# Reloading the experts' results behind the scatters of the tiles that hold tokens, with one batch of eight summed on GpSimd

## The chip, the cores and the metric

The kernel runs on one core of a Trainium2 chip. The metric is the device time of one execution in microseconds, the median of several runs. An execution has a span (from its first to its last instruction on the core) and a little time around it.

## What is computed

One layer of a transformer in float32, on 8 sequences of 512 tokens with 128 features: attention with 8 query heads and one key and value head, then a layer of 9 experts of which each token uses two. The second part, cut to what matters here:

```python
logits = jnp.einsum('bsh,he->bse', x, Wr)
probs = jax.nn.softmax(logits, axis=-1)
topk_w, topk_idx = jax.lax.top_k(probs, TOP_K)          # TOP_K = 2 of 9 experts
topk_w = topk_w / jnp.sum(topk_w, axis=-1, keepdims=True)
...
gate = jax.nn.silu(jnp.einsum('th,ehi->tei', xf, Wg))
hidden = gate * jnp.einsum('th,ehi->tei', xf, Wu)
out = jnp.einsum('tei,eih,te->th', hidden, Wd, cw)
...
x = x + attention(layernorm(x)); x = x + experts(layernorm(x))
```

The router's counts on the reference's inputs (pairs of a token and an expert): 820, 916, 753, 1231, 909, 838, 1009, 953 and 763 for experts 0 to 8, together 8192.

## The kernel before

**Attention and dispatch.** Eight batches of 512 tokens go through attention one after the other. VectorE adds the attention's output to x in `x_all`, which stays in SBUF for the whole kernel (`x_all[:, b*T:(b+1)*T]` is batch b). Each token's normalised row is scattered twice by GpSimd (line 416) into `xs_dram`, in a region for each expert.

**Expert tiles.** The rows of an expert are worked off in tiles of 128. The number of tiles with tokens depends on the counts and lies between 64 and 72; the program always runs `TILES` = 72, in four rounds of `NB` = 16 (`ROUNDS` = 4) and one of `REST` = 8. Tiles behind the last one with tokens read pad rows and write their results to pad rows behind the 8192 real ones. VectorE works out which tile belongs to which expert in two goes: the first `EARLY` = 24 tiles from the counts of six batches, the other 48 (`expert_tiles(False)`, `late_rise`, `tile_experts`, `tile_skips`, `tile_rows`) during round 0; `cum[:, E-1]` is then the number of tiles with tokens among these 48. A tile is loaded by SyncE (line 358), transposed, multiplied with the gate and up weights and with the down weights by TensorE (lines 809, 532, 533, 536, 824, 835), scaled by ScalarE into `ys` (line 1015), and its 128 rows are scattered by GpSimd to `y_dram` (line 508, `results`), each row to the place of its token and choice. Tile slot i has a semaphore `y_out[i]`, which stands at 16 times the number of scatters that slot has finished.

**The end.** SyncE waits for all scatters, slot by slot (line 388), then issues one load for each batch, 512 KB (line 391), from `y_dram` into `y_in[b]`: two results for each token. VectorE adds both to `x_all` (lines 1433 and 1434), and SyncE stores the batch in `out` (line 396) as its sum is done, in the order 0 to 7. The eight `y_in` are carved from memory of earlier stages: `vw13` (two), `pr` (two), `kT_in`, `qT_in` and `wd_sb` (two). `pr` also holds `ys`, `hid` and `hidT` of the expert tiles, and `wd_sb` is their down weights, so these four can be written only when the last tile is done.

The order on every engine is that of the program; DMAs issued by SyncE run on one queue (q1), the scatters of GpSimd on another (q0), both on the same 16 DMA engines.

Of the kernel before, what the change touches and what calls it, by code (L numbers as in the profile page):

```python
# [30 lines left out]
BF16, I32 = mybir.dt.bfloat16, mybir.dt.int32  # L31
ALU = mybir.AluOpType
# [3 lines left out]
B, T, D = 8, 512, 128  # L36
H = 8
QT = T // 128
NTOK = B * T
NT = NTOK // 128  # L40
E, I, TOPK = 9, 352, 2
# [10 lines left out]
TILES = -(-(TOPK * NTOK // 128 + E - 1) // NX) * NX  # L52
# [6 lines left out]
NB = 2 * NX  # L59
ROUNDS = TILES // NB  # L60
REST = TILES - ROUNDS * NB
assert REST == NX


FULL = -(-(TOPK * (B - 2) * T - E * 127) // 128)
EARLY = 3 * NX
# [18 lines left out]
C_J = C_LE + E * E  # L85
# [33 lines left out]
def block_kernel(nc, x, wq, bq, wkv, bkv, wo, wr, wg, wu, wd, consts, dest, positions, out):  # L119
    ctx = ExitStack()  # L120
    with ctx:
        def sb(name, shape, dt=F32):
            return ctx.enter_context(nc.sbuf_tensor(name, shape, dt))

        def sem(name):
            return ctx.enter_context(nc.semaphore(name))

        xs_dram = nc.dram_tensor("xs_dram", (XS_ROWS, ROW), F32, kind="Internal").ap()
        y_dram = nc.dram_tensor("y_dram", (Y_ROWS, D), F32, kind="Internal").ap()


        cst = sb("cst", [128, C_END])
# [14 lines left out]
        wd_sb = sb("wd_sb", [128, E, IC, D])  # L147
# [5 lines left out]
        x_all = sb("x_all", [128, NT * D])  # L153
# [14 lines left out]
        vw13 = sb("vw13", [128, QT - 1, H * D])  # L168
# [11 lines left out]
        oT = sb("oT", [128, T])  # L180


        payload = sb("payload", [128, QT, TOPK, ROW])
# [19 lines left out]
        padrows = sb("padrows", [128, E, ROW])  # L203
# [6 lines left out]
        cum = sb("cum", [128, E])  # L210
# [6 lines left out]
        row_tab = sb("row_tab", [128, TILES], I32)  # L217
        e_tab = sb("e_tab", [128, TILES], I32)
        fill_i = sb("fill_i", [128, E], I32)

        pr_flat = pr[:, :, :].rearrange("p a n -> p (a n)")
        p13_flat = pT13[:, :, :].rearrange("p a n -> p (a n)")

        def carve(flat, shapes):
            at, views = 0, []
            for a, n in shapes:
                v = flat[:, at:at + a * n]
                views.append(v.rearrange("p (a n) -> p a n", n=n) if a > 1 else v)  # L230
                at += a * n
            return views
# [7 lines left out]
        done = xn[:, :, :].rearrange("p t n -> p (t n)")  # L240
# [4 lines left out]
        wo_in = vw13[:, 2, :]  # L245
        wvT, wo_sum = carve(p13_flat, [(1, D), (1, H * D // 2)])

        y_in = [vw13[:, 0, :], vw13[:, 1, :]] + carve(pr_flat, [(1, 2 * T), (1, 2 * T)])
        y_in += [w[:, :, :].rearrange("p a n -> p (a n)") for w in (kT_in, qT_in)]
        y_in += carve(wd_sb[:, :, :, :].rearrange("p e c n -> p (e c n)"), [(1, 2 * T), (1, 2 * T)])  # L250

        bank = [ctx.enter_context(nc.psum_tensor(f"bank{i}", [128, 512], F32)) for i in range(8)]

# [47 lines left out]
        m_xT = sem("m_xT"); m_g = sem("m_g"); m_u = sem("m_u"); m_hT = sem("m_hT"); m_y = sem("m_y")  # L301
        m_xTc = sem("m_xTc"); m_sg = sem("m_sg"); m_hid = sem("m_hid"); m_hTc = sem("m_hTc"); m_ys = sem("m_ys")
        y_ld = [sem(f"y_ld{i}") for i in range(B)]
        dve_fin = sem("dve_fin"); out_st = sem("out_st")


        LD_B, LD_O = 16 * 3, 16 * 3
# [10 lines left out]
        @block.sync  # L318
        def _(sp):
            xv = x.rearrange("b (t p) d -> p (b t) d", p=128)  # L320
            xs3 = x_all[:, :].rearrange("p (t d) -> p t d", d=D)
            sp.dma_start(xs3[:, 0:QT, :], xv[:, 0:QT, :]).then_inc(ld_x0, 16)
            sp.dma_start(ident, consts[:, C_ID:C_ID + 128]).then_inc(ld_id, 16)
            for dst, src in ((bkv_sb[:, :], bkv), (pe_sb[:, :], positions), (bq_sb[:, :], bq)):
                sp.dma_start(dst, src).then_inc(ld_b, 16)
            sp.dma_start(cst[:, C_MASK:C_END], consts[:, C_MASK:C_END]).then_inc(ld_c, 16)
            for dst, src in ((wo_in.rearrange("p (h n) -> p h n", n=D), wo.rearrange("(h p) n -> p h n", p=D)),
                             (wr_sb[:, :], wr), (dst0[:, :], dest)):
                sp.dma_start(dst, src).then_inc(ld_o, 16)
            for b in range(1, B):  # L330
                sp.dma_start(xs3[:, b * QT:(b + 1) * QT, :], xv[:, b * QT:(b + 1) * QT, :]).then_inc(ld_x, 16)
            for e in range(E):
                if e == 2:
                    sp.wait_ge(pad_ready, 1)
                    sp.dma_start(xs_dram[E * CAP:XS_ROWS, :].rearrange("(m p) r -> p m r", p=128),
                                 sparerows).then_inc(pad_out, 16)
                if e > 1:
                    sp.wait_ge(pool_gu, e - 1)
                for k, w in enumerate((wg, wu)):
                    sp.dma_start(wgu_in[:, e % 2, k * I:(k + 1) * I], w[e, :, :]).then_inc(ld_gu[e % 2], 16)  # L340
            for c in range(IC):
                n = min(128, I - c * 128)
                if n < 128:
                    sp.wait_ge(wd_zero, 1)
                sp.dma_start(wd_sb[0:n, :, c, :],
                             wd[:, c * 128:c * 128 + n, :].rearrange("e i n -> i e n")).then_inc(ld_moe, 16)

            sp.wait_ge(dve_tab, 1)

            def table_entries(table, at, n, limit):  # L350
                return nc.values_load_multi_w_load_instructions(
                    table[0:1, bass.ds(at, n)], engines=(mybir.EngineType.SP,), min_val=0, max_val=limit,
                    skip_runtime_bounds_check_because="made of counts of tokens")[1]

            def load_tile(g, i, row):
                if not (isinstance(g, int) and g == 0):
                    sp.wait_ge(y_out[i], g * 16)
                sp.dma_start(xs[i], xs_dram[bass.ds(row, 128), :]).then_inc(xs_in[i], 16)

            def load_tiles(g, start, n):  # L360
                rows = []
                for i in range(start, start + n, 4):
                    rows += table_entries(row_tab, g * NB + i, 4, XS_ROWS - 128)
                for i in range(n):
                    load_tile(g, start + i, rows[i])

            sp.wait_ge(rows_free, B - 1)
            load_tiles(0, 0, NX)
            load_tiles(0, NX, NX)

            sp.wait_ge(dve_tab, 2)
            for n in range(0, E, 3):
                ends = table_entries(fill_i, n, 3, (E - 1) * CAP + NTOK)
                for i in range(3):
                    sp.dma_start(xs_dram[bass.ds(ends[i], 128), :], padrows[:, n + i, :]).then_inc(fill_out, 16)
            load_tiles(1, 0, NX)
            sp.wait_ge(dve_tab, 3)
            sp.wait_ge(pad_out, 16)
            sp.wait_ge(fill_out, 16 * E)
            sp.wait_ge(xs_out, 16 * SCATTERS * B)  # L380
            load_tiles(1, NX, NX)
            with sp.Fori(2, ROUNDS) as g:
                load_tiles(g, 0, NX)
                load_tiles(g, NX, NX)
            load_tiles(ROUNDS, 0, NX)

            for i in range(NB):
                sp.wait_ge(y_out[i], 16 * (ROUNDS + (1 if i < REST else 0)))
            for b in range(B):
                lo = b * T * TOPK  # L390
                sp.dma_start(y_in[b].rearrange("p (t d) -> p t d", d=D),
                             y_dram[lo:lo + T * TOPK, :].rearrange("(p t) d -> p t d", p=128)).then_inc(y_ld[b], 16)
            ov = out.rearrange("b (t p) d -> p (b t) d", p=128)
            for b in range(B):
                sp.wait_ge(dve_fin, b + 1)
                sp.dma_start(ov[:, b * QT:(b + 1) * QT, :], xs3[:, b * QT:(b + 1) * QT, :]).then_inc(out_st, 16)
            sp.wait_ge(out_st, 16 * B)


        @block.gpsimd  # L400
        def _(pool):
# [102 lines left out]
            def results(g, i):  # L504
                pool.wait_ge(m_ys, g * NB + i + 1)
                if not isinstance(g, int):
                    passed(pool)
                pool.indirect_dma_start(  # L508
                    y_dram[:, :], bass.IndirectOffsetOnAxis(ap=xs[i][:, D:D + 1].bitcast(I32), axis=0),
                    ys[:, i % NX, :], None).then_inc(y_out[i], 16)  # L510
# [11 lines left out]
                    results(g, i)  # L522
            for i in range(REST):
                results(ROUNDS, i)


        @block.tensor
# [516 lines left out]
        def _(dve):  # L1044
# [4 lines left out]
            def link(ins):  # L1049
                count["n"] += 1  # L1050
                ins.then_inc(dve_step, 1)
                dve.wait_ge(dve_step, count["base"] + count["n"])
# [202 lines left out]

            def late_rise():

                link(dve.tensor_tensor(rise[:, :], taken[:, 0:E], taken[:, 1:E + 1], ALU.subtract))
                link(dve.tensor_tensor(rise[:, :], rise[:, :], ntile[:, :], ALU.add))

# [166 lines left out]
            m_hidden_t(ROUNDS, REST - 1)  # L1427


            for b in range(B):  # L1430
                dve.wait_ge(y_ld[b], 16)
                xb = x_all[:, b * T:(b + 1) * T]
                link(dve.tensor_tensor(xb, xb, y_in[b][:, 0:T], ALU.add))
                dve.tensor_tensor(xb, xb, y_in[b][:, T:2 * T], ALU.add).then_inc(dve_fin, 1)


INPUTS = ("L0_attn_x", "L0_attn_Wq", "L0_attn_bq", "L0_attn_Wkv", "L0_attn_bkv", "L0_attn_Wo",
# [21 lines left out]
```

## Time and profile before

| | us |
|---|---|
| median of 3 runs | 653.42 (652.19 to 654.42) |
| profiled execution, device time | 654.11 |
| profiled execution, span | 652.3 |
| TensorE busy | 599.8 (92%) |
| VectorE busy | 453.7 (70%) |
| ScalarE busy | 399.7 (61%) |
| GpSimd busy | 413.2 (63%) |

All times of a trace are microseconds from the start of the span. The profile is of one execution; a share of busy time is a mean over stages with different limits. A wait is put down to what ended last before the waiting instruction went on. For DMAs the rows give the time of the issue on SyncE's or GpSimd's queue and, apart from that, the time from the issue to the landing.

### The profile page before, as it was taken

The page shows a single profiled execution, that of the slowest core. Times are in us where ns is not written, and L with a number is a line of the kernel's source. Part 1 is how long each engine was busy: PE and PEld are TensorE (multiplying, and loading weights), DVE is VectorE, ACT ScalarE, POOL GpSimd, SP SyncE. Part 2 cuts the span into 40 slices and gives each one's busy share as a digit, 9 for nine tenths or more (in the row PEclk, how much of TensorE's full clock was granted, in tenths as well). Part 3 has the DMA queues.
Part 4 walks back from the last instruction along what each step waited for, and adds up shares of the span by engine and source line. Part 5 has one row for each costly group of instructions (what it writes and reads, how often), then busy time and mean ns, then how long its engine had stood idle before and what let it go on. Part 6 is the DMA issues. An engine that isn't in the chain of part 4 may idle for free.

```text
span 652.3 us, 13780 instructions
## 1 busy us (share of the span) xinstructions
PE 599.8 (92%) x3787; PEld 520.7 (80%) x3788; DVE 453.7 (70%) x1432; ACT 399.7 (61%) x1095; POOL 413.2 (63%) x503
## 2 busy tenths in 40 slices
PE   7899899999989999998999999999999999999940
PEld 6688788778867878886887888778799999999940
DVE  5768676876857687776678677887579666656626
ACT  3877676677666767765776777577644444444420
POOL 4998964697469459746855874785555744435430
PEclk9999999999999999998999999999999999999995
DMA  9221400000000000000000000002012331222129
GB/s 268 82 68 45 122 2 2 10 26 1 2 18 17 1 5 29 0 2 14 21 1 1 29 4 1 13 21 67 17 38 80 93 96 57 65 60 63 36 90 321
DMA packets 34859, 30.78 MB, mean 47 GB/s; under 512 B 4880, under 2 KB 31216, under 8 KB 34800
## 3 DMA queue, kind: packets, MB, share of 16 engines
q1 hardware_dynamic: 30160, 20.51, 11.3%
q0 software_dynamic: 4352, 8.99, 4.1%
q10 hardware_dynamic: 288, 0.66, 0.3%
q8 instruction: 18, 0.29, 0.2%
q14 instruction: 41, 0.34, 0.2%
HBM read 17.93 MB, written 12.21 MB: 46 GB/s over the span
## 4 chain that ended last, share of the span: by engine, by line
PE 54%; POOL 17%; DVE 11%; issue 9%; DMA 3%; ACT 3%; SPq 2%; DVEq 0%; POOLq 0%; ACTq 0%
PE bank L532 8%; PE bank L536 8%; PE bank L533 8%; POOL xs_dram L416 7%; PE bank L835 6%; PE bank L640 6%; POOL pr L438 5%; PE bank L661 3%; PE bank L824 3%; POOL qT L431 2%; PE bank L665 2%; POOL qT L429 2%; DMA wd_sb<-y_dram 2%; DVE pr L1119 1%; PE bank L658 1%
## 5 line engine op out<-in xcount | busy, mean ns | idle before, releaser
L919 ACT ACTIVATE pr<-pr,nmax 128x128 f32<-128x128 f32 (+3 forms) x256 | 141.8, 555 | 102.4 <-DVE nmax L1119 101.9
L438 POOL TENSOR_TENSOR pr<-pr,rinv 128x128 f32<-128x128 f32 (+2 forms) x192 | 115.2, 629 | 45.4 <-DVE rinv L1126 45.0
L1119 DVE CUSTOM_DVE_ANT_0 pr<-bank,cst 128x128 f32<-128x128 f32 (+3 forms) x256 | 114.0, 488 | 4.1 <-PE bank L536 1.0
L640 PEld LDWEIGHTS bank<-cst,pr 128*128 128x128 f32 x640 | 75.7, 141 | 40.3 <-issue 11.5
L640 PE MATMUL bank<-cst,pr 128*128 128x128 f32 x640 | 91.6, 274 | 9.6 <-POOL pr L438 6.8
L1107 DVE SCALAR_TENSOR_TENSOR qT_in<-bank,bq_sb,pe_sb 128x512 f32<-128x512 f32 x64 | 48.0, 749 | 62.5 <-PE bank L536 55.4
L431 POOL TENSOR_TENSOR qT<-qT_in,qT 128x512 fp32r<-128x512 f32 x64 | 82.0, 1282 | 5.2
L429 POOL CAST qT<-qT_in 128x512 fp32r<-128x512 f32 x64 | 39.7, 620 | 71.1 <-DVE qT_in L1107 70.5
L416 POOL DMA_INDIRECT xs_dram<-payload,slot x64 | 63.7, 995 | 17.7 <-issue 14.5
L532 PE MATMUL bank<-kT,qT 128*128 128x256 f32 (+2 forms) x192 | 70.0, 364 | 0.8 <-POOL qT L431 0.8
L933 ACT COPY pT<-bank 128x384 f32<-128x384 f32 x128 | 59.3, 479 | 18.3 <-PE bank L640 18.1
L533 PE MATMUL bank<-kT,qT 128*128 128x256 f32 (+2 forms) x192 | 64.9, 338 | 0.0
L536 PE MATMUL bank<-kT,qT 128*128 128x256 f32 (+2 forms) x192 | 64.8, 338 | 0.0
L508 POOL DMA_INDIRECT y_dram<-pr,wgu_in x40 | 38.4, 960 | 36.6 <-ACT pr L1015 33.7
L835 PE MATMUL bank<-wd_sb,pr 128*128 x432 | 60.2, 276 | 0.6 <-ACT pr L1015 0.6
L835 PEld LDWEIGHTS bank<-wd_sb,pr 128*128 128x128 f32 x432 | 53.9, 192 | 0.8 <-issue 0.8
L532 PE MATMUL bank<-wgu_sb,xsT 128*128 x144 | 53.2, 369 | 0.8 <-issue 0.8
L508 POOL DMA_INDIRECT y_dram<-pr,xs x32 | 30.6, 957 | 34.5 <-ACT pr L1015 32.9
L926 ACT ACTIVATE pr<-pr,rinv 128x512 f32<-128x512 f32 x64 | 46.5, 727 | 8.8 <-DVE rinv L1126 8.8
L661 PE MATMUL bank<-pT,vw 128*128 128x384 f32 x128 | 51.7, 485 | 0.0
L1371 DVE TENSOR_TENSOR pr<-pT,bank 128x352 f32<-128x352 f32 x72 | 37.4, 520 | 20.1 <-ACT pT L1006 16.9
L1130 DVE TENSOR_TENSOR pTl<-bank,pTh 128x512 fp32r<-128x512 f32 x64 | 43.5, 680 | 10.4 <-ACT pTh L933 10.1
(181 smaller groups left out, 1517.6 us busy)
## 6 DMA issues: line engine op xcount, KB each, us to landing
wgu_in<-xs_dram SPq DMA_DIRECT2D x40, 65.0 KB, 1.8
xs<-xs_dram SPq DMA_DIRECT2D x32, 65.0 KB, 1.8
x_all<-L_attn_x SPq DMA_DIRECT2D x8, 256.0 KB, 5.4
out<-x_all SPq DMA_DIRECT2D x8, 256.0 KB, 6.3
wgu_in<-L_ffn_Wg SPq DMA_DIRECT2D x9, 176.0 KB, 2.4
wgu_in<-L_ffn_Wu SPq DMA_DIRECT2D x9, 176.0 KB, 2.5
wd_sb<-L_ffn_Wd SPq DMA_DIRECT2D x2, 576.0 KB, 6.6
xs_dram<-payload,slot POOLq DMA_INDIRECT x64
```

The source lines that it names most:

```text
L416: pool.indirect_dma_start(xs_dram[:, :], bass.IndirectOffsetOnAxis(ap=slot[:, k, t:t + 1], axis=0), payload[:, t, k, :], None).then_inc(xs ...
L431: pool.tensor_tensor(qT[1][:, h % 2, :], qT_in[:, h % 2, :], qT[0][:, h % 2, :].bitcast(F32), ALU.subtract).then_inc(pool_ql, 1)
L438: pool.tensor_tensor(p, p, rinv[:, h % 2, qt:qt + 1].broadcast_to((128, (qt + 1) * 128)), ALU.mult).then_inc(pool_pn, 1)
L508: pool.indirect_dma_start(y_dram[:, :], bass.IndirectOffsetOnAxis(ap=xs[i][:, D:D + 1].bitcast(I32), axis=0), ys[:, i % NX, :], None).then ...
L532: pe.matmul(out, w[0], x[0], start=True, stop=False)
L533: pe.matmul(out, w[1], x[0], start=False, stop=False)
L536: return pe.matmul(out, w[0], x[1], start=False, stop=True)
L640: last = pe.transpose(t_bank[j][:, n * 128:(n + 1) * 128], pr[:, h % 2, PR[qt] + kt * 128:PR[qt] + (kt + 1) * 128], ident)
L661: pe.matmul(o_bank[:, 128:T], vw13[:, 0, w], pT13[:, h % 2, 0:384], start=False, stop=False)
L835: last = pe.matmul(bank[7][:, 0:D], hidT[:, i % 2, c * 128:(c + 1) * 128], wd_flat[:, bass.ds(e * (IC * D) + c * D, D)], start=(c == 0), s ...
L919: act.activation(p, p, ACT.Exp, bias=nmax[:, h % 2, qt:qt + 1], scale=-1.0, accum_out=rsum[:, h % 2, qt:qt + 1]).then_inc(act_p, 1)
L1119: dve.tensor_tensor_reduce(out=pr[:, h % 2, PR[qt]:PR[qt + 1]], in0=s_bank[qt], in1=cst[:, C_MASK + T - w:C_MASK + T], scale=-SCALE, scala ...
```

## The change

It does four things.

- SyncE loads, for each of the eight slots of the last round, a count from `landed_i`: 80 (five scatters) where the slot's last tile holds tokens, 64 (four scatters) where it doesn't. It waits for these counts before the reloads, and for 80 on all eight at the very end of the program. VectorE works out `landed_i` with two operations in `late_rise`.
- The eight `y_in` are other memory: the three parts of `vw13`, `kT_in`, `qT_in`, `payload`, `padrows`, and for batch 7 the pair `done` (`xn`) and `oT`, which is loaded in two halves (one for each of the two results).
- GpSimd sums batch 4, behind its last scatter; VectorE sums the other seven.
- The stores are issued in the order 0, 1, 2, 3, 5, 4, 6, 7.

```diff
+POOL_SUMS = (4,)
+DVE_SUMS = (0, 1, 2, 3, 5, 6, 7)
+STORE_ORDER = (0, 1, 2, 3, 5, 4, 6, 7)
...
+        landed = sb("landed", [128, REST])
+        landed_i = sb("landed_i", [128, REST], I32)
...
-        y_in = [vw13[:, 0, :], vw13[:, 1, :]] + carve(pr_flat, [(1, 2 * T), (1, 2 * T)])
+        y_in = [vw13[:, kt, :] for kt in range(QT - 1)]
         y_in += [w[:, :, :].rearrange("p a n -> p (a n)") for w in (kT_in, qT_in)]
-        y_in += carve(wd_sb[:, :, :, :].rearrange("p e c n -> p (e c n)"), [(1, 2 * T), (1, 2 * T)])
+        y_in += [payload[:, :, :, :].rearrange("p t k r -> p (t k r)")[:, 0:2 * T],
+                 padrows[:, :, :].rearrange("p e r -> p (e r)")[:, 0:2 * T]]
+        y_in = [(f, (f[:, 0:T], f[:, T:2 * T])) for f in y_in] + [(None, (done, oT[:, :]))]
...
+            ends = [sp.value_load(landed_i[0:1, i:i + 1], min_val=16 * ROUNDS, max_val=16 * (ROUNDS + 1))
+                    for i in range(REST)]
             for i in range(NB):
-                sp.wait_ge(y_out[i], 16 * (ROUNDS + (1 if i < REST else 0)))
+                sp.wait_ge(y_out[i], ends[i] if i < REST else 16 * ROUNDS)
             for b in range(B):
                 lo = b * T * TOPK
-                sp.dma_start(y_in[b].rearrange("p (t d) -> p t d", d=D),
-                             y_dram[lo:lo + T * TOPK, :].rearrange("(p t) d -> p t d", p=128)).then_inc(y_ld[b], 16)
+                rows = y_dram[lo:lo + T * TOPK, :].rearrange("(p t) d -> p t d", p=128)
+                whole, halves = y_in[b]
+                if whole is not None:
+                    sp.dma_start(whole.rearrange("p (t d) -> p t d", d=D), rows).then_inc(y_ld[b], 16)
+                else:
+                    for k in range(TOPK):
+                        sp.dma_start(halves[k].rearrange("p (t d) -> p t d", d=D),
+                                     rows[:, k * QT:(k + 1) * QT, :]).then_inc(y_ld[b], 16)
             ov = out.rearrange("b (t p) d -> p (b t) d", p=128)
-            for b in range(B):
-                sp.wait_ge(dve_fin, b + 1)
+            for b in STORE_ORDER:
+                if b in POOL_SUMS:
+                    sp.wait_ge(pool_fin, POOL_SUMS.index(b) + 1)
+                else:
+                    sp.wait_ge(dve_fin, DVE_SUMS.index(b) + 1)
                 sp.dma_start(ov[:, b * QT:(b + 1) * QT, :], xs3[:, b * QT:(b + 1) * QT, :]).then_inc(out_st, 16)
+            for i in range(REST):
+                sp.wait_ge(y_out[i], 16 * (ROUNDS + 1))
             sp.wait_ge(out_st, 16 * B)
...
+            for n, b in enumerate(POOL_SUMS):
+                pool.wait_ge(y_ld[b], 16 * (1 if y_in[b][0] is not None else TOPK))
+                xb = x_all[:, b * T:(b + 1) * T]
+                pool.tensor_tensor(xb, xb, y_in[b][1][0], ALU.add).then_inc(pool_half, 1)
+                pool.wait_ge(pool_half, n + 1)
+                pool.tensor_tensor(xb, xb, y_in[b][1][1], ALU.add).then_inc(pool_fin, 1)
...
             def late_rise():
+                link(dve.tensor_scalar(landed[:, :], cst[:, C_J + ROUNDS * NB - EARLY:C_J + TILES - EARLY],
+                                       cum[:, E - 1:E], 16.0, ALU.is_lt, ALU.mult))
+                dve.tensor_scalar(landed_i[:, :], landed[:, :], 16.0 * ROUNDS, None, ALU.add)
...
-            for b in range(B):
-                dve.wait_ge(y_ld[b], 16)
+            for b in DVE_SUMS:
+                dve.wait_ge(y_ld[b], 16 * (1 if y_in[b][0] is not None else TOPK))
                 xb = x_all[:, b * T:(b + 1) * T]
-                link(dve.tensor_tensor(xb, xb, y_in[b][:, 0:T], ALU.add))
-                dve.tensor_tensor(xb, xb, y_in[b][:, T:2 * T], ALU.add).then_inc(dve_fin, 1)
+                link(dve.tensor_tensor(xb, xb, y_in[b][1][0], ALU.add))
+                dve.tensor_tensor(xb, xb, y_in[b][1][1], ALU.add).then_inc(dve_fin, 1)
```

## Rows read from the trace of the kernel before

**Rows 1.** The page: busy tenths in 40 slices of the span.

```profile
PE   7899899999989999998999999999999999999940
...
DMA  9221400000000000000000000002012331222129
```

**Rows 2.** The chain that ended last, 620 to 653: start, us, what.

```profile
629.21 2.22 DMA y_dram<-pr,wgu_in
...
631.58 0.03 issue
631.64 0.03 issue
...
631.86 0.33 SPq L391
...
635.22 10.54 DMA wd_sb<-y_dram
```

**Rows 3.** The waits of SyncE's queue, 560 to 653: total, times, longest.

```profile
SPq L388 <- DMA y_dram<-pr,wgu_in: 29.3, 1, 29.3
```

**Rows 4.** The order of time: start us, us, what [idle before <- what ended it].

```profile
622.13 0.95 POOL L508 DMA_INDIRECT y_dram<-pr,wgu_in  x1 [1.12 <-ACT pr L1015]
...
625.02 0.55 DVE L1377 COPY pr<-bank 128x384 f32<-128x384 f32 x1
...
635.38 0.69 DVE L1433 TENSOR_TENSOR x_all<-x_all,vw 128x512 f32<-128x512 f32 x1 [8.55 <-DMA vw<-y_dram]
636.11 0.69 DVE L1434 TENSOR_TENSOR x_all<-x_all,vw 128x512 f32<-128x512 f32 x1
636.72 0.69 DVE L1433 TENSOR_TENSOR x_all<-x_all,vw 128x512 f32<-128x512 f32 x1
...
645.78 0.69 DVE L1433 TENSOR_TENSOR x_all<-x_all,wd_sb 128x512 f32<-128x512 f32 x1 [0.16 <-DMA wd_sb<-y_dram]
646.51 0.69 DVE L1434 TENSOR_TENSOR x_all<-x_all,wd_sb 128x512 f32<-128x512 f32 x1
```

**Rows 5.** Stretches: busy us of each engine, then TensorE's clock, DMA share, GB/s.

```profile
624.00:626.00 2.00, 1.75 (x15) 1.57 (x14) 0.99 (x2) 0.83 (x2) 0.95 (x1) 1.00 0.10 33
...
634.00:635.00 1.00, 0.00 (x0) 0.00 (x0) 0.00 (x0) 0.00 (x0) 0.00 (x0) 0.50 0.99 401
...
649.00:650.00 1.00, 0.00 (x0) 0.00 (x0) 0.00 (x0) 0.00 (x0) 0.00 (x0) 0.50 1.15 346
```

**Rows 6.** Line 391, all; line 396, last issue (ns) and landing; line 396, all.

```profile
DMA to landing us min/median/max: 3.5/7.2/10.5
L396 SPq DMA_DIRECT2D out<-x_all x1: 557/557/557, 647.7 to 647.7; - x1
DMA to landing us min/median/max: 4.2/4.2/4.2
DMA to landing us min/median/max: 3.7/6.3/9.0
```

**Rows 7.** Lines 431, 1094, 1210: ns min/median/max; then 407 us in order of time.

```profile
L431 POOL TENSOR_TENSOR qT<-qT_in,qT x64: 1263/1282/1298, 13.7 to 454.8; 128x512 fp32r<-128x512 f32 x64
L1094 DVE TENSOR_TENSOR kT<-kT_in,kT x8: 693/1709/1712, 12.4 to 407.3; 128x512 fp32r<-128x512 f32 x8
L1210 DVE TENSOR_SCALAR cnt<-cnt x1: 1964/1964/1964, 416.6 to 416.6; 128x9 f32<-128x9 f32 x1
...
407.20 1.27 POOL L431 TENSOR_TENSOR qT<-qT_in,qT 128x512 fp32r<-128x512 f32 x1
407.31 1.71 DVE L1094 TENSOR_TENSOR kT<-kT_in,kT 128x512 fp32r<-128x512 f32 x1 [0.20 <-ACT kT L895]
```

**Rows 8.** The order of time in round 0, 498 to 505.

```profile
498.70 0.16 DVE L1258 TENSOR_TENSOR rise<-taken 128x9 f32<-128x9 f32 x1
...
501.66 0.29 DVE L1381 TENSOR_TENSOR xsT<-bank,xsT 128x128 fp32r<-128x128 f32 x1
...
502.32 0.41 PE L532 MATMUL bank<-wgu_sb,xsT 128*128 x1
```

More of the change, by code:

```diff
@@ L62 @@
 assert REST == NX
+assert ROUNDS * NB * 128 <= TOPK * NTOK
+POOL_SUMS = (4,)
+DVE_SUMS = (0, 1, 2, 3, 5, 6, 7)
+STORE_ORDER = (0, 1, 2, 3, 5, 4, 6, 7)
 FULL = -(-(TOPK * (B - 2) * T - E * 127) // 128)
@@ L303, in block_kernel @@
         y_ld = [sem(f"y_ld{i}") for i in range(B)]
-        dve_fin = sem("dve_fin"); out_st = sem("out_st")
+        dve_fin = sem("dve_fin"); pool_half = sem("pool_half"); pool_fin = sem("pool_fin"); out_st = sem("out_st")
         LD_B, LD_O = 16 * 3, 16 * 3
```

## The prediction, made before the changed kernel was run

> **What bounds the kernel now.** I read the page first, then the chain of waits, then the order of time at the end. TensorE is busy 92% of the span, and the page's tenths show it at 9 in nearly every slice until the last two [rows 1]; the last slice has TensorE and ScalarE at 0 while the DMA row stands at 9. So there are two regimes: about 630 us set by TensorE, then a tail that the DMA engines fill. The diff touches the first regime only with a few small instructions and rebuilds the second, so the tail is where the number comes from.
>
> The chain of waits in the tail [rows 2] reads: the scatter of the last tile is issued by GpSimd at 629.21 and lands 2.22 us later (631.43); SyncE steps through its waits; it issues eight reloads from 631.86 on; the last reload lands 10.54 us after 635.22, at 645.76; VectorE's two adds for batch 7 end at 647.20; the last store is issued at 647.66 and lands 4.2 us later, at 651.9 [rows 6]; the span ends at 652.3. SyncE had waited 29.3 us at line 388 [rows 3], so nothing else keeps it.
>
> In the tail the 16 DMA engines are full: share 0.99 at 634 to 635, 1.15 at 649 to 650 [rows 5], with about 400 GB/s while it reads and 346 GB/s while it writes. 4.19 MB of reloads at 0.40 to 0.42 MB/us are 10.2 us, 2.10 MB of stores at 0.346 are 6.1 us: 16.3 us of transfers in the 17.7 us between 632.6 and 650.3. VectorE is nearly balanced with that: 0.72 + 0.61 us per batch from start to start [rows 4], and waits only 0.16 us before batch 7 [rows 4].
>
> **The shortened wait (term 1).** The change waits for the scatters of the tiles of the last round that hold tokens, and for the others only up to the round before. How many hold tokens follows from the reference's router on its inputs: the nine experts get 820, 916, 753, 1231, 909, 838, 1009, 953 and 763 rows, in tiles of 128 that is 7+8+6+10+8+7+8+8+6 = 68. The last round has tiles 64 to 71, so 64 to 67 are waited for and 68 to 71 are not. The closest count is 763 against 768, so 68 is firm. Tile 71's scatter is issued at 629.21 [rows 2], tile 67's at 622.13 [rows 4]: 7.08 us earlier. With the same 2.22 us it lands at 624.35. SyncE then has twelve further waits instead of eight, at 0.06 us each by the spacing in the chain [rows 2]: +0.25 us. A wait on a loaded register may cost more than one on a constant; no row shows one here, the bounds are 0 and 0.3 us for each of the four that stand behind tile 67's; I take 0, since they are otherwise the same step. First reload issued at 625.03 instead of 631.86: **6.83 us earlier**. The eight loads of counts into registers stand ahead of the wait and are covered by its 29.3 us, of which 22 remain.
>
> The engines still have to do tiles 68 to 71. VectorE's last piece of tile work starts at 625.02 and takes 0.55 us [rows 4], ends at 625.6; the first reload lands at 625.03 + 3.5 = 628.5 [rows 6]. So VectorE is free for the sums and no bound moves to it. The last scatter lands at 631.4, well before the end, which alone now waits for it. The new reload targets are memory that the experts do not use, so nothing of the tile work waits for a reload or the other way round; without them this overlap would not exist, and they cost nothing by themselves.
>
> **Company in the DMA stream (term 2).** The scatters of tiles 69, 70 and 71 now run beside the reloads. At 624 to 626 us the DMA share is 0.10 for one such scatter in 2 us [rows 5], that is 0.2 us of all engines: 3 x 0.2 = 0.6 us. Batch 7 is loaded in two halves, with runs of 2 KB instead of 4 KB: at the stores' rate of 346 GB/s [rows 5] instead of 410 its 0.52 MB would take 0.24 us more, at the same rate 0; I take 0.1. **-0.7 us**, bounds 0 and 1.0. Its extra issue (eight issues start within 3.36 us, 631.86 to 635.22 [rows 2], so 0.48 each) ends before the first store is due.
>
> **GpSimd's batch (term 3).** Batch 4 costs GpSimd two adds of 512 columns. The nearest row is line 431, the same operation on two inputs in SBUF: 1282 ns [rows 7], so 2.6 us with the semaphore between them, against 1.33 us that it takes off VectorE. But the two engines disturb each other. Line 1094, a VectorE operation of two SBUF inputs, takes 693 ns when GpSimd is elsewhere and 1709 ns in the median; at 407.31 it starts 0.11 us behind a GpSimd add of 1.27 us and ends 0.55 us after that one [rows 7]. So it waited for the whole of the other instruction. The sums are of just that kind.
> The Trainium skill says the same (SBUF — State Buffer, "Who interferes with whom"): a VectorE instruction with two SBUF inputs and a GpSimd instruction that reads SBUF exclude each other, and the later one waits until the first is done. By that rule the sum would hold two full blocks of 1.28 us less the 1.33 us saved, and the trace agrees with it.
>
> In numbers, taking the landings of before, shifted by 6.83 and up to 0.7 back: batch 3 is summed by about 635.1, batch 4 lands at 635.0, batch 5 at 636.3, 6 at 638.0, 7 at 639.6. GpSimd adds 635.0 to 636.3 almost alone, its second add runs into VectorE's batch 5, and one add of either waits for the other. Batch 5 then ends near 639.0 instead of 637.7, 6 near 640.4, 7 near 641.8 instead of 641.0. Without any blocking the cost is 0; with blocking on both adds it is 2.56 - 1.33 = 1.2 us. Between these my timeline gives 0.8 us on the last add.
>
> Behind SyncE's wait for GpSimd stand the stores of batches 6 and 7. GpSimd should be done at about 638.3, before batch 6 is, so this wait ends with nothing late. GpSimd itself has nothing queued behind the sum.
>
> **The end (term 4).** If the DMA stream alone set the end, it would come 6.83 - 0.7 = 6.1 us earlier, and the 0.8 us of term 3 would lie beside it. If the last add sets it, the store of batch 7 is issued near 641.9 with less queued before it than at 647.66, where it took 4.2 us; the quickest store took 3.7 us [rows 6]. That gives 641.9 + 3.7 + 0.44 (from the landing to the span's end) = 646.0, a gain of 6.3. The two meet; I take the stream and **0.2 us** for what is not hidden: 5.9 us.
>
> **The small instructions in round 0 (term 5).** Two VectorE operations on eight columns join line 1258, which takes 0.16 us with the next start 0.20 us later: 0.4 us in a stretch where VectorE has no idle time [rows 8]. TensorE's next matmul there starts at 502.32, 0.37 us after VectorE's line 1381 ends (501.66 + 0.29) [rows 8]. So at most a little of it shows: bounds 0 and 0.4, taken 0.1. If that cover were gone, it would be the whole 0.4 us. **-0.1 us.**
>
> **Sum.** 6.83 - 0.7 - 0.2 - 0.1 = 5.8 us off the profiled span of 652.3, so 646.5. Around the span lie 654.11 - 652.3 = 1.8 us, unchanged: 648.3 for a run like the profiled one. Its time is 0.7 above the median of 653.42, so I take the 5.8 off the median: **647.6 us**.
>
> **Rivals.**
> *GpSimd is starved.* VectorE's adds follow one another with hardly a gap (0.03 us); if GpSimd gets its inputs only when VectorE has stopped, its adds run from about 641 to 643.8. The stores of 4, 6 and 7 are issued at 643.8, 644.3 and 644.8, the last lands 4.2 us later, and the span ends at 649.4: gain 2.9, 650.5 us. For it: the blocking row 1094. Against it: VectorE waits for landings before batches 5, 6 and 7, and each such pause lets GpSimd in. Chance 0.14.
> *The other side: GpSimd's sum holds the stores so long that the kernel is slower.* The place is SyncE's wait before store 4; from its end to the span's end are two issues (1.0), a landing (4.2) and 0.44, that is 5.6 us. It decides from 646.7 on, and is more than 0.3% slower once the sum ends after 648.7, which means 13.7 us for two adds of 1.28. The longest block that the trace shows is 1.96 us (line 1210, nine columns, behind GpSimd) [rows 7]. Price at that point: 655.4. Chance 0.02.
> *The change doesn't do what it says*: the counts come out so that all eight tiles are waited for. Then the reloads start where they did, term 3 adds its 0.8 at most and term 5 its 0.1: 653.4 to 654.3. Against it: 44 tiles are left after the 24 early ones, and the comparison is with 40 to 47. Chance 0.05.
> *A larger gain*: the tail has less backlog, the blocking doesn't occur (batch 7 added by 641.0), stores land in 3.7 us or a little less: span 645.1, gain 7.2, 646.2 us and somewhat below. Chance 0.09.
>
> **How the numbers follow.** The forecast has 0.70. About 0.3% (2 us) is what a measurement of this kernel can tell from no change; that puts the border at 651.5. Faster: 0.70 + 0.14 + 0.09 = 0.93. Same 0.05, slower 0.02. The range takes the bounds of terms 2 to 5 (gain 4.9 to 7.2), the scatter of about 0.7 of the runs, and reaches to the starved case on one side: 645.6 to 650.5.
>
> **What would show it.** The first reload issued near 625.0, right behind tile 67's scatter; no idle of 8.55 us of VectorE but one of about 3; two GpSimd adds of 1.28 us from about 635; one VectorE add of more than 1.2 us next to them; the last add near 641.8 and the last store's landing near 646. If the issue stands near 631.9, term 1 is wrong; if it is right and the end is late, look at the order GpSimd sum, store 4, stores 6 and 7. The prediction fails if a queue that I took for free, the reloads' own transfers beside the scatters above all, runs slower than its rows of before.

## The result, and the profile after

| | before | after |
|---|---|---|
| median | 653.40 us (6 runs, 652.19 to 654.42) | 648.92 us (6 runs, 648.04 to 649.04) |
| profiled execution, device time and span | 654.11, 652.3 | 648.89, 647.0 |
| scatter of tile 67, of tile 71 | 622.13, 629.21 | 622.24, 629.38 |
| first reload issued | 631.86 | 624.64 |
| last add ends | 647.20 | 641.90 |
| tail: from the first reload's issue to the span's end | 20.4 | 22.4 |

The ratio is 0.9927, 95% interval 0.9910 to 0.9943, so the change takes off 3.7 to 5.9 us. I had said 647.6. In the order of time, scatters, reloads and sums of the changed kernel (start us, us, what, and the idle time before with what ended it; these rows answer to [rows 4]):

```profile
622.24 0.96 POOL L532 DMA_INDIRECT y_dram<-pr,wgu_in  x1 [1.12 <-ACT pr L1046]
...
624.64 1.28 SPq L407 DMA_DIRECT2D vw<-y_dram  x3
...
626.41 0.56 DVE L1412 COPY pr<-bank 128x384 f32<-128x384 f32 x1 [0.70 <-PE bank L855]
...
628.56 0.69 DVE L1468 TENSOR_TENSOR x_all<-x_all,vw 128x512 f32<-128x512 f32 x1 [1.59 <-DMA vw<-y_dram]
...
629.38 1.43 POOL L532 DMA_INDIRECT y_dram<-pr,wgu_in  x1 [0.62 <-ACT pr L1046]
...
632.75 0.69 DVE L1468 TENSOR_TENSOR x_all<-x_all,vw 128x512 f32<-128x512 f32 x1 [1.35 <-DMA vw<-y_dram]
...
635.66 1.25 POOL L553 TENSOR_TENSOR x_all<-x_all,qT_in 128x512 f32<-128x512 f32 x1 [4.85 <-DMA qT_in<-y_dram]
636.87 0.69 DVE L1468 TENSOR_TENSOR x_all<-x_all,payload 128x512 f32<-128x512 f32 x1 [1.28 <-DMA payload<-y_dram]
636.99 1.70 POOL L555 TENSOR_TENSOR x_all<-x_all,qT_in 128x512 f32<-128x512 f32 x1
637.60 1.63 DVE L1469 TENSOR_TENSOR x_all<-x_all,payload 128x512 f32<-128x512 f32 x1
...
641.21 0.69 DVE L1469 TENSOR_TENSOR x_all<-x_all,oT 128x512 f32<-128x512 f32 x1
```

SyncE issues the first reload 2.40 us behind tile 67's scatter, where before it was 2.65 us behind tile 71's. VectorE's idle time before its first sum has gone from 8.55 to 1.59 us. GpSimd's second add and VectorE's second add of batch 5 get in each other's way: 1.70 instead of 1.25 us, 1.63 instead of 0.69.

The head of the kernel has not moved: tile 67's scatter stands at 622.24 against 622.13. So everything is in the tail: it begins 7.22 us earlier and lasts 1.9 us longer, which leaves the 5.3 us between the two spans. The stretches of the changed kernel show where it got longer (busy us of each engine, TensorE's clock, DMA share, GB/s; they answer to [rows 5]):

```profile
635.00:636.00 1.00, 0.00 (x0) 0.00 (x0) 0.59 (x1) 0.00 (x0) 0.34 (x1) 0.50 1.02 414
636.00:637.00 1.00, 0.00 (x0) 0.00 (x0) 0.13 (x1) 0.00 (x0) 0.92 (x2) 0.50 0.84 217
...
639.00:640.00 1.00, 0.00 (x0) 0.00 (x0) 0.96 (x3) 0.00 (x0) 0.00 (x0) 0.50 1.15 351
640.00:641.00 1.00, 0.00 (x0) 0.00 (x0) 1.00 (x2) 0.00 (x0) 0.00 (x0) 0.50 0.91 271
641.00:642.00 1.00, 0.00 (x0) 0.00 (x0) 0.86 (x2) 0.00 (x0) 0.00 (x0) 0.50 0.94 277
642.00:643.00 1.00, 0.00 (x0) 0.00 (x0) 0.00 (x0) 0.00 (x0) 0.00 (x0) 0.50 0.96 291
643.00:644.00 1.00, 0.00 (x0) 0.00 (x0) 0.00 (x0) 0.00 (x0) 0.00 (x0) 0.50 0.96 290
```

Before, the last stores ran at a share of 1.15 and 346 GB/s up to the end [rows 5]. Here the rate falls to 271 to 291 GB/s at 640 and stays there until the last store is through; below this is called the slow phase of the stores. The reloads are late too: batch 3 was there 8.1 us after the first issue before (its load went out at 633.18 and took 6.8), and 9.5 us after it now (625.96 + 8.2).

### The profile page after: what moved, and what is told of

Read it like the earlier page. It is cut to its first block, busy times and chain, and to the rows that moved or that the text cites. A ratio compares the mean times of both kernels' runs of the same rounds, so it can differ in the third digit from the quotient of the medians.

```text
span 647.0 us, 13811 instructions
## 1 busy us (share of the span) xinstructions
PE 601.1 (93%) x3787; PEld 521.6 (81%) x3788; DVE 453.4 (70%) x1432; ACT 400.2 (62%) x1095; POOL 416.8 (64%) x505
## 4 chain that ended last, share of the span: by engine, by line
PE 54%; POOL 17%; DVE 11%; issue 9%; DMA 3%; ACT 3%; SPq 1%; DVEq 0%; POOLq 0%; ACTq 0%
PE bank L563 8%; PE bank L567 8%; PE bank L564 8%; POOL xs_dram L440 7%; PE bank L671 6%; PE bank L866 6%; POOL pr L462 5%; PE bank L692 4%; PE bank L855 3%; POOL qT L455 2%; PE bank L696 2%; POOL qT L453 2%; DMA payload<-y_dram 2%; DVE pr L1150 1%; PE bank L688 1%
## 5 line engine op out<-in xcount | busy, mean ns | idle before, releaser
L1406 DVE TENSOR_TENSOR pr<-pT,bank 128x352 f32<-128x352 f32 x72 | 37.4, 520 | 20.4 <-ACT pT L1037 17.2
```

## The experiments

Each changes the kernel with the change in it. Theory A: the scatters of tiles 68 to 71, which now run beside the reloads, lengthen the stream. Theory B: the ninth DMA and the halves of batch 7 do. Theory L: the blocking between GpSimd and VectorE does (an add of one engine has to wait for the whole of an add of the other). The tail in the tables is always from the first reload's issue to the end of the span, in the profiled execution of each, so that it is free of what happens in the 622 us ahead of it. Each kernel has one profiled execution (the changed kernel two, with tails of 22.4 and 22.1), so a difference of 0.3 us between two tails says nothing.

**Wait for all eight scatters.**

```diff
-                sp.wait_ge(y_out[i], ends[i] if i < REST else 16 * ROUNDS)
+                sp.wait_ge(y_out[i], 16 * (ROUNDS + (1 if i < REST else 0)))
```

> The changed kernel with one edit: the reloads wait for all eight scatters of the last round, as before the change. It takes away the earlier start and the company of the late scatters and keeps the new memory, the halves of batch 7 and GpSimd's batch. If the earlier start is what the change brings, the time is back at 653 to 654.5 us. Theory A (the scatters of tiles 68 to 71 slow the reload stream): from the first reload's issue to batch 2's landing it takes 6.0 us plus the issue's 0.9, as before the change, and not 1.2 us more; the last landing comes 14 us after the first issue. Theory B (the stream is longer because batch 7 is loaded in halves): batch 2 lands as before the change but the last landing comes 15 us or more after the first issue.

Measured: 654.48 us, ratio to the kernel before 1.0021 (1.0009 to 1.0034). First reload at 631.41, tail 20.2 us. The whole gain is gone, so the earlier start is what the change brings; the new memory, the halves and GpSimd's batch together bring nothing (the lower end of the interval is even above 1, by 0.6 us). The landings: batch 2 is summed from 638.63, 7.2 us after the first issue (8.1 in the changed kernel, 6.9 before), the last reload lands 9.6 us after its issue at 635.42, 13.6 after the first issue (15.7 in the changed kernel). That speaks against theory B: the halves are in this kernel too, and the stream is as short as before.

**Leave out the scatters of tiles 68 to 71.**

```diff
-            for i in range(REST):
+            for i in range(REST // 2):
                 results(ROUNDS, i)
+            pool.wait_ge(m_ys, TILES)
```

> The changed kernel without the scatters of tiles 68 to 71, which hold no tokens: all results that are read are still written. Theory A: the stream gets back most of the 1.8 us that it lost, the span is 1.0 to 1.8 us shorter, 647.2 to 648 us. Theory B: no change, 648.9.

Measured: 647.79 us, ratio 0.9907 (0.9886 to 0.9929); tail 20.6 us. The tail is 1.7 us shorter than the changed kernel's with everything else in place, blocking included. What was moved in it (DMA queues, packets, MB, share of the 16 engines, first the changed kernel, from its first reload on):

```profile
q1 hardware_dynamic: 5520, 6.29, 81.8%
q0 software_dynamic: 128, 0.26, 3.1%
```

and in the kernel without those scatters, with one stretch of its stores:

```profile
q1 hardware_dynamic: 5520, 6.29, 89.8%
...
641.00:642.00 1.00, 0.00 (x0) 0.00 (x0) 0.61 (x1) 0.00 (x0) 0.00 (x0) 0.50 1.15 345
```

The 0.26 MB of four scatters at 345 GB/s are 0.76 us. The other 0.9 us go with the stores' rate, 345 GB/s here and 290 in the changed kernel. That it was the scatters that slowed the stores is not shown by this: the run without them and with VectorE alone, below, has the slow phase too.

**VectorE sums all eight; batch 7 loaded whole; both.**

```diff
-POOL_SUMS = (4,)
-DVE_SUMS = (0, 1, 2, 3, 5, 6, 7)
-STORE_ORDER = (0, 1, 2, 3, 5, 4, 6, 7)
+POOL_SUMS = ()
+DVE_SUMS = (0, 1, 2, 3, 4, 5, 6, 7)
+STORE_ORDER = (0, 1, 2, 3, 4, 5, 6, 7)
```

> The changed kernel with all eight batches summed by VectorE and stored in the order 0 to 7. If GpSimd's sum and the blocking cost nothing because batch 6 lands later than that (my reading of the trace after): 648.9 plus 0 to 0.5, since VectorE has one more batch (1.33 us) in a stretch in which it waits 1.3 us. If the blocking costs what my prediction took (0.8 us on the last add, part of it hidden), it is 0.2 to 0.8 faster.

```diff
-        y_in = [...] + [(None, (done, oT[:, :]))]
+        y_in += [wq_sb[0][:, :].bitcast(F32)]
+        y_in = [(f, (f[:, 0:T], f[:, T:2 * T])) for f in y_in]
```

> The changed kernel with batch 7 loaded by one DMA into the memory of the split query weights, in place of two halves. Theory B: the last landing comes 1 to 1.5 us earlier, and the store whose issue is held for 3.1 us is that of batch 4's place in the order and not that of batch 3, since the queue holds one DMA less; the time is 647.5 to 648.3. Theory A: the landing up to batch 6 is unchanged and the time within 0.3 us of 648.9.

Measured: VectorE alone 647.94 us, ratio 0.9917 (0.9899 to 0.9936), tail 21.4; whole batch 7 648.25 us, ratio 0.9924 (0.9902 to 0.9946), tail 21.7. Neither ratio leaves the interval of the changed kernel. The last add came 16.3 us after the first issue with VectorE alone, against 17.3, and the tail was 1.0 us shorter, without a slow phase. The 1.0 us between the medians is a little more than either case of the expectation allowed. To decide, the two together were run beside the changed kernel:

> The changed kernel itself once more, as the yardstick for the other three runs on the same chip: 648.5 to 649.2 us.

> Only the shortened wait and the new memory: VectorE sums all eight, stores in the order 0 to 7, batch 7 loaded whole. If GpSimd's batch costs about 1 us by blocking VectorE (the run with VectorE alone: last add 16.3 us after the first reload's issue, against 17.3), this is 0.8 to 1.3 us faster than the changed kernel run beside it. If GpSimd's batch is hidden behind a late landing of batch 6, it is within 0.3 us.

Measured: changed kernel 649.14 us, ratio 0.9922 (0.9905 to 0.9938), tail 22.1; both edits 649.27 us, ratio 0.9926 (0.9909 to 0.9942), tail 21.7. No difference in the medians, and 0.4 us in the tails and in the last adds (16.8 us after the first issue, against 17.15). Theory B is out as a cause that can be measured. The held store issue (an issuing instruction of SyncE that takes some 3 us, where most take 0.4 to 0.8) moved by one place, as I expected, in one of the two kernels with batch 7 whole. Of the DMAs that SyncE issues in the tail it is the 13th: the fourth store where nine reloads go ahead, the fifth where eight do. Here it is before the change, in the changed kernel, and with both edits:

```profile
L396 SPq DMA_DIRECT2D out<-x_all x1: 3043/3043/3043, 642.8 to 642.8; - x1
...
L418 SPq DMA_DIRECT2D out<-x_all x1: 3143/3143/3143, 635.6 to 635.6; - x1
...
L419 SPq DMA_DIRECT2D out<-x_all x1: 3142/3142/3142, 638.1 to 638.1; - x1
```

With batch 7 whole alone no issue took more than 1.42 us, and yet its tail was no shorter than that with both edits.

**Two batches on GpSimd.**

```diff
+POOL_SUMS = (4, 5)
+DVE_SUMS = (0, 1, 2, 3, 6, 7)
+STORE_ORDER = (0, 1, 2, 3, 4, 6, 5, 7)
```

> The changed kernel with two batches (4 and 5) summed by GpSimd and six by VectorE; store order 0, 1, 2, 3, 4, 6, 5, 7. Doubling the disputed step. Theory L (the blocking costs time: each GpSimd add of 1.25 us holds up a VectorE add that follows it, and is held up by one): the adds that are blocked double in number and the time is 0.5 to 2 us above the changed kernel's. If GpSimd's share relieves VectorE: equal or up to 0.5 us faster.

Measured: 648.63 us, ratio 0.9923 (0.9905 to 0.9941), tail 22.1. Here is VectorE at its end:

```profile
638.75 0.82 DVE L1468 TENSOR_TENSOR x_all<-x_all,padrows 128x512 f32<-128x512 f32 x1 [3.53 <-DMA padrows<-y_dram]
639.60 1.64 DVE L1469 TENSOR_TENSOR x_all<-x_all,padrows 128x512 f32<-128x512 f32 x1
...
641.87 0.69 DVE L1469 TENSOR_TENSOR x_all<-x_all,oT 128x512 f32<-128x512 f32 x1
```

The blocked pair is there, but VectorE had waited 3.53 us for a landing ahead of it, so the number of blocked adds did not double as the expectation wanted. The last add ends 18.2 us after the first issue, 1.0 later than in the changed kernel beside it (17.15), and the tail is the same 22.1. It doesn't follow that the sums are off the path. Just ahead of the last stores the DMA engines had little to do:

```profile
641.00:642.00 1.00, 0.00 (x0) 0.00 (x0) 0.96 (x3) 0.00 (x0) 0.00 (x0) 0.50 0.55 174
642.00:643.00 1.00, 0.00 (x0) 0.00 (x0) 0.56 (x1) 0.00 (x0) 0.00 (x0) 0.50 0.82 242
```

In this kernel the end is thus set by the last add with the store behind it, which lands 3.5 us after its issue, against 4.5 in the changed kernel, and in the changed kernel by stores that are still queued (see term 4 below); the two limits are close to each other. Against theory L stands that no median moved: 648.63 with twice the work on GpSimd, 649.14 in the changed kernel, 649.27 with GpSimd's batch and the halves taken away. An effect of some tenths of a microsecond is not excluded by that.

**Counts as constants.**

```diff
-                link(dve.tensor_scalar(landed[:, :], ...))
-                dve.tensor_scalar(landed_i[:, :], landed[:, :], 16.0 * ROUNDS, None, ALU.add)
...
-            ends = [sp.value_load(landed_i[0:1, i:i + 1], ...) for i in range(REST)]
+            ends = [16 * (ROUNDS + (1 if i < 4 else 0)) for i in range(REST)]
```

> The changed kernel with the waits on constants (five scatters for slots 0 to 3, four for slots 4 to 7, right for these inputs alone) and without the two VectorE operations and the eight register loads. My terms 1 and 5: the counts cost 0.1 us in round 0 and nothing at the wait, so the time is 0 to 0.3 us below the changed kernel's. If loaded counts are dear, 0.5 us or more.

Measured: 648.68 us, ratio 0.9918 (0.9902 to 0.9934); not to be told from the changed kernel (649.14 beside it). The loaded counts cost nothing that shows.

**The scatters of tiles 68 to 71 behind the last landing.**

```diff
-            for i in range(REST):
+            for i in range(REST // 2):
                 results(ROUNDS, i)
...
+            pool.wait_ge(y_ld[B - 1], 16 * TOPK)
+            for i in range(REST // 2, REST):
+                results(ROUNDS, i)
```

> The changed kernel with the scatters of tiles 68 to 71 (no tokens, right for these inputs alone) issued behind GpSimd's sum and the landing of batch 7, beside the last stores instead of beside the first reloads. The tail from the first reload's issue to the span's end was 22.4 and 22.1 us in the changed kernel and 20.6 without the scatters. If the scatters cost their share of the stream wherever they are (theory bytes), the tail is again 21.4 to 22.4 us and the time 648 to 649. If they are dear only beside the reloads (theory mixing), batch 3 lands about 8.8 us after the first issue instead of 9.5, the tail is 20.6 to 21.3 and the time 0.7 to 1.5 us below the changed kernel's; the end could also be held by the last scatter, issued 4 us later, which would give 21.5 or more.

Measured: 652.33 us, ratio 0.9981 (0.9968 to 0.9994), tail 24.6. The end was held by the last scatter, as the last clause allowed, and by more than its landing. Stretches near the end, and what SyncE's queue waited for:

```profile
644.00:645.00 1.00, 0.00 (x0) 0.00 (x0) 0.00 (x0) 0.00 (x0) 0.02 (x1) 0.50 0.46 153
645.00:646.00 1.00, 0.00 (x0) 0.00 (x0) 0.00 (x0) 0.00 (x0) 0.00 (x0) 0.50 0.01 4
646.00:647.00 1.00, 0.00 (x0) 0.00 (x0) 0.00 (x0) 0.00 (x0) 0.00 (x0) 0.50 0.00 0
...
SPq L126 <- PEq L126: 3.1, 1, 3.1
```

Nothing moves after 645, and the span ends at 649.1; the wait at the program's end is 3.1 us, where it is 0.2 in the changed kernel. So the run doesn't say what it was made for. It does say that reloads may be late without company: batch 3 was summed from 633.98, 9.45 us after the first issue, as in the changed kernel (9.5) and not as without the scatters (8.8). The landing of one batch is no clean measure of theory A.

**No scatters and VectorE alone; stores on ScalarE's queue.** The first takes both edits shown above.

> The scatters of tiles 68 to 71 left out (all results that are read are still written) and all eight batches summed by VectorE. If the stream sets the end and GpSimd's batch is neutral: as without the scatters alone, tail 20.3 to 20.7 us, ratio to the kernel before 0.990 to 0.991. If GpSimd's batch costs 0.5 us or more by itself: tail under 20.2 us.

Measured: 649.00 us, ratio 0.9941 (0.9924 to 0.9958), tail 21.6: one microsecond more than without the scatters alone, which neither expectation had. The stretches show what goes with it: from 15 us after the first issue on the rate is 286 to 311 GB/s, not at 345. So the slow phase comes without company too. It is a second effect, apart from the bytes of theory A.

```diff
+            for b in STORE_ORDER:
+                if b in POOL_SUMS:
+                    act.wait_ge(pool_fin, POOL_SUMS.index(b) + 1)
+                else:
+                    act.wait_ge(dve_fin, DVE_SUMS.index(b) + 1)
+                act.dma_start(ov[:, b * QT:(b + 1) * QT, :], xs3[:, b * QT:(b + 1) * QT, :]).then_inc(out_st, 16)
```

> The changed kernel with the eight stores issued on ScalarE's queue instead of SyncE's. In the trace after, the issue of batch 3's store was held for 3.1 us on SyncE's queue. If that holding lets the stream run dry, the tail is 0.5 to 1.5 us shorter. If the DMA engines are full anyway, the stores now take turns with the reloads, the last reload lands 1 to 2 us later and the time is the same or up to 1 us longer.

Measured: 648.63 us, ratio 0.9933 (0.9916 to 0.9950), tail 21.2. No slow phase:

```profile
642.00:643.00 1.00, 0.00 (x0) 0.00 (x0) 0.89 (x2) 0.00 (x0) 0.00 (x0) 0.50 1.15 345
643.00:644.00 1.00, 0.00 (x0) 0.00 (x0) 0.00 (x0) 0.00 (x0) 0.00 (x0) 0.50 1.15 347
```

The last add is as late as in the changed kernel (17.2 us after the first issue), the tail 0.9 to 1.1 us shorter, as the first case of the expectation had it, and no issue of a store took more than 0.80 us. The median doesn't show it beyond its interval.

**Rows without a token not written, and stores on ScalarE's queue**, right for any inputs.

```diff
-                    ys[:, i % NX, :], None).then_inc(y_out[i], 16)
+                    ys[:, i % NX, :], None, bounds_check=TOPK * NTOK - 1, oob_is_err=False).then_inc(y_out[i], 16)
```

with the edit of the stores above.

> A version for any inputs that follows the runs so far: the changed kernel, in which every scatter of results skips the rows behind the 8192 real ones by a bound on the index (so a tile without tokens moves nothing), and with the stores issued on ScalarE's queue. If the 0.26 MB of the four scatters beside the reloads cost their share (0.76 us), and the slow phase of the stores (290 GB/s) doesn't occur on ScalarE's queue, the tail is 20.2 to 20.8 us after the first reload's issue, against 22.1 and 22.4 in the changed kernel, and the time 647 to 648.3 us. If the bound makes GpSimd's scatter longer than 0.96 us, that stays hidden up to 2.07 us, the distance of two tiles. If the skipped rows still cost the engines as much as written ones, the tail is 21.2 as with the stores on ScalarE's queue alone, and the time 648.2 to 648.9.

Measured: 647.40 us, ratio 0.9907 (0.9893 to 0.9922), tail 20.9. The queues from its first reload on, and GpSimd's scatters (busy us, mean ns | idle before):

```profile
q0 software_dynamic: 128, 0.00, 0.5%
...
L525 POOL DMA_INDIRECT y_dram<-pr,wgu_in x40 | 39.7, 992 | 36.3 <-ACT pr L1039 31.1 <-issue 5.2
```

The skipped rows move nothing: 0.5% of the engines instead of 3.1%. A scatter takes 0.99 us instead of 0.97. The tail lies between the two cases of the expectation (20.2 to 20.8, and 21.2), the time in the first. The skip was not run without the other edit. This is the fastest version that was run for any inputs, 5.95 us below the kernel before. Its gain over the changed kernel is 1.5 to 1.7 us between medians that were not taken side by side; the two intervals overlap (from 0.9910 to 0.9922), so that part is likely and not certain.

The tails together:

| kernel | tail, us | slow phase of the stores |
|---|---|---|
| before | 20.4 | no |
| wait for all eight | 20.2 | no |
| without the four scatters | 20.6 | no |
| rows skipped, ScalarE's queue | 20.9 | no |
| ScalarE's queue | 21.2 | no |
| VectorE alone | 21.4 | no |
| no scatters, VectorE alone | 21.6 | yes |
| batch 7 whole; both; constants | 21.7, 21.7, 21.7 | yes |
| changed kernel, two executions | 22.4, 22.1 | yes |
| two batches on GpSimd | 22.1 | yes |
| late scatters | 24.6 | scatters beside the stores |

Among those without a slow phase the four scatters cost 0.3 to 0.8 us (21.2 and 21.4 against 20.9 and 20.6); among those with it 0.1 to 0.8 (21.6 against 21.7 to 22.4). The 0.76 us of bytes stand at the upper end of both. The only pair without a slow phase that differs in nothing but the rows moved (21.2 and 20.9, both with the stores on ScalarE's queue) gives 0.3, which is no more than two executions of one kernel differ by. So that the scatters cost something is likely; how much of the 0.76 us is not shown.

## Why the prediction came out as it did

**Term 1, the shortened wait**, stood. Four of eight tiles are waited for, and the first reload went out 7.22 us earlier, 6.83 said. The 0.4 us that I said too little were the steps through SyncE's waits: I charged 0.06 us for each of four more, and the distance from scatter to reload became 0.25 us shorter instead. One reading was wrong beside it: VectorE's last piece of tile work is not the one at 625.02 but a second one, at 626.41 in the changed kernel, which ends at 626.97. It was still done 1.59 us before the first sum, where I had expected an idle time of about 3.

**Term 2, company in the stream**, is the term that failed by size. I said 0.7 with bounds of 0 and 1.0; the tail grew by 1.9 us. Its bytes were nearly right (0.76 us for four scatters, 0.6 said for three), though the runs don't show that they cost this much. What was missing is the slow phase: 4.7 us at 271 to 291 instead of 345 GB/s are 0.8 us. The two are 1.6 of the 1.9 us; the rest stays open, and so does what brings the slow phase on. I had taken the 346 GB/s of [rows 5] as the stores' own rate in every tail, from one trace that had no other. The extra for the halves of batch 7 (0.1) was never seen.

**Term 3, GpSimd's batch**, had the mechanism right, and the medians show no cost of it: GpSimd's adds took 1.25 and 1.70 us, a VectorE add 1.63. I had put one add of each behind the other, and that is what the trace has. The last add ended at 641.90, 641.8 said; that these agree so well is partly luck, since the reloads started 0.4 us earlier than I had it and the last batch came 15.7 us after the first issue instead of 14.6.
This is the exclusion that the Trainium skill states (SBUF — State Buffer, "Who interferes with whom"), and the trace agrees with it: VectorE's 1.63 us end 0.54 us after GpSimd's add does (639.23 against 638.69).

**Term 4, the end**, was right in its choice, that the stream sets it, and wrong in its number, since it took the stream of term 2. The other way of working it out, 3.7 us and 0.44 behind the last add, gave 646.0 and the span ended at 647.0: the last store took 4.5 us in the slow phase, because the stores ahead of it were still being moved (the four before it land 0.9 us apart, the last of them at 644.97, 3 us after the last store's issue). The margin is thin: with two batches on GpSimd the stream had a gap before the last stores, and the last add set the end.

**Term 5** stood. The two operations take 0.22 and 0.17 us at 498.56 and 498.82, the operation behind them (line 1258 before) starts at 498.90 instead of 498.70 [rows 8], and TensorE's matmul that waits for a DMA stands at 504.66, where it was at 504.69.

**The sum.** 5.8 us said, 5.3 between the profiled spans: +0.4 in term 1, -1.2 in term 2, +0.3 in terms 4 and 5. The medians give 4.5 here and 5.0 in the repeat. The range of gains, 4.9 to 7.2, was set too high in its lower end by the bound of term 2, and the median's 4.5 lies outside it. That the time of 648.92 lay in the stated range is owed to the 0.7 us added for the scatter of the runs (up to 649.2) and to the reach for the starved case, not to the terms.

**The rivals.** GpSimd was not starved: it got its second add in behind one VectorE add, and without a further pause of VectorE, which I had thought it would need. Nor did the sum hold the stores. The wait did get shorter. The larger gain would have needed a stream without company, and the version that skips the rows and stores on ScalarE's queue has a tail of 20.9 us, near the 20.4 of before.

## What to carry to other kernels

When a transfer-bound tail is started earlier under work that goes on, charge it with all bytes of that work, and don't take a rate read from one trace as fixed. Time the tail by itself (first issue to end) in every version, because the 620 us ahead of it scatter by as much as the effects. Two engines that fight over an add cost nothing that could be measured here, where both wait for landings; rows that nobody reads cost their share of the engines until the scatter skips them.

## What was not expected of the hardware

The stores at the end run at one of two rates, about 345 GB/s (share 1.15) or about 290 (share 0.96), for microseconds at a time. The low one was in 7 of the 12 profiled tails with the stores on SyncE's queue, in neither of the two with the stores on ScalarE's, and with and without scatters beside (in an eighth tail, that of the late scatters, the stores slowed down too, but there with the scatters themselves in the stream). What selects it was not found; that ScalarE's queue avoids it rests on two profiled executions. One thing goes with it. In the seven tails with the low rate the issue of the fifth store ended 15.1 to 15.9 us after the first reload's issue, in the other seven 13.8 to 14.9 us after it. This was read off afterwards and no run sets it by itself, so it is a place to look and not a cause.

A program whose last GpSimd scatter is issued at 643.06 ended at 649.1 with the DMA engines at rest from 645 on, with a wait of 3.1 us at its end that is 0.2 in the changed kernel. Why was not tried.

The scatter of the runs comes from ahead of the tail. In the execution with the earliest scatter of tile 67 (621.42) TensorE was granted the full clock, 2.4 GHz, throughout 300 to 360 us; in a late one (623.58) the mean in the same stretch was 0.94. First the former:

```profile
300.00:360.00 60.00, 56.87 (x334) 47.41 (x333) 43.71 (x150) 43.92 (x119) 42.69 (x55) 1.00 0.03 11
```

```profile
300.00:360.00 60.00, 57.65 (x325) 48.49 (x323) 42.48 (x150) 42.48 (x117) 41.50 (x52) 0.94 0.03 9
```

The other executions fall in line when all stretches of 20 us ahead of 620 are taken. The six with a mean of 1.00 in each have this scatter at 621.42 to 622.18 and the four with one stretch of 0.83, at 180 or at 300 us, at 623.47 to 623.69. The four with one or two stretches of 0.91 lie at 622.13 and 622.24 (one) and at 622.86 and 623.36 (two). Between the two executions shown the head of the kernel differs by 2.2 us, as much as anything that was left to explain in the tail.
